# Row sums of a streamed product: a column of ones in the weights instead of added strips

## The chip, the cores and the metric

The kernel runs on one core of one Trainium2 chip. The metric is device time in microseconds (us). The kernel before took 142.11 us, the median of three runs (142.04 to 142.53).

## The reference

`r_inputs` is a float32 matrix x of 1024 x 12500, uniform in 0 to 1. `L0_rec_embeddings` is a float32 matrix E of 12500 x 64. The output is 1024 x 64:

```python
out = jnp.matmul(inputs, embeddings)              # 1024 x 64
s = jnp.sum(inputs, axis=-1, keepdims=True)       # 1024 x 1
out = jnp.where(s > 0, out / s, jnp.zeros_like(out))
```

So every one of the 1024 rows of x needs 64 products and its own sum, and the result is their quotient, or zero where the sum is not above zero. All of it is float32.

## The kernel before, in words

The host packs x transposed and E side by side into one array: 12500 rows (the contraction), each of 1024 values of x and 64 of E, padded with zeros to a whole number of rows for the last chunk. A chunk is 128 such rows on the 128 partitions. There are 98 chunks, the last one with 96 rows. They come in 29 tiles: 22 of four chunks (2176 KB each), three of two, four of one. Each tile is one DMA issued by SyncE (L121) into one of nine ring slots; from the tenth on, SyncE waits until the tile that held the slot has been multiplied and added.

**TensorE** (L131 to L171). For each chunk, E's 64 columns are the stationary weights and x's 1024 columns the moving operand, in two halves of 512. Half 0 accumulates into PSUM partitions 0 to 63 of `acc`, half 1 into partitions 64 to 127 of the same bank:

```python
mm = nc.tensor.matmul(acc[DIM * h:DIM * (h + 1), :], slot(n)[0:k, c, BATCH:WIDTH], ...
```

A float32 product is written as one call and stands in the trace as two matmuls, each with a weight load: 98 chunks x 2 halves x 2 are the 392 matmuls of L134.

**The row sums** come by two ways. In each tile of four chunks, VectorE adds the first three (L182, 3072 columns at a time, into `wide_sum`); near the end it adds chunk by chunk into `tail_sum` (L193). The fourth chunk of each tile, and at the end `wide_sum` and `tail_sum`, are multiplied on TensorE by a block of ones of 32 columns (`sum_rows`, L139 to L145): four calls, one for each group of 32 PSUM partitions, each over 256 columns of x. They accumulate in `sum_ps`.

**The end.** After the last chunk ScalarE copies `acc` to SBUF in two pieces (L226), TensorE turns it in four transposes of 128 x 128 (L170), VectorE turns the sums in blocks (L200), takes their reciprocal and a mask (L203, L204), multiplies (L213) and copies under the mask (L218), in two halves. SyncE and ScalarE store one half each.

The order of the work is written out by hand on each engine, with semaphores between them.

Of the kernel before, what the change touches and what calls it, by code (L numbers as in the profile page):

```python
# [4 lines left out]
P = 128  # L5
CHUNK_TILE = 4
BODY = 22
WIDE = 17
SIZES = [CHUNK_TILE] * BODY + [2] * 3 + [1] * 4
LAST_ROWS = 96  # L10
SLOTS = 9
ROWS_PADDED = P * (sum(SIZES) - 1) + LAST_ROWS


def rec_kernel(nc: bass.Bass, packed: bass.AP, out: bass.AP):
    fp32 = mybir.dt.float32
    u32 = mybir.dt.uint32
    ALU = mybir.AluOpType
    AX = mybir.AxisListType
# [3 lines left out]
    DIM, HALF = 64, 512  # L23
    BATCH = 2 * HALF
    WIDTH = BATCH + DIM
    QUAD = 32
    GROUPS = P // QUAD
    BLOCKS = BATCH // P
    C = CHUNK_TILE
    ADDED = C - 1  # L30
    TILES = len(SIZES)
    LAST = TILES - 1
    FLUSH_AFTER = WIDE + 1

    ctx = ExitStack()
    with ctx:  # L36
# [9 lines left out]
        ring = [sb(f"ring{i}", [P, C, WIDTH]) for i in range(SLOTS)]  # L46
        wide_sum = sb("wide_sum", [P, ADDED, BATCH])
        tail_sum = sb("tail_sum", [P, BATCH])
        ones = sb("ones", [P, QUAD])
        ident = sb("ident", [P, P])  # L50
        turned = sb("turned", [P, BLOCKS * QUAD])
        inverse = sb("inverse", [P, BLOCKS])
        positive = sb("positive", [P, BLOCKS], u32)
        acc_sb = sb("acc_sb", [P, HALF])
        scaled = sb("scaled", [P, BLOCKS, DIM])
        result = sb("result", [P, BLOCKS, DIM])

        acc = ps("acc", [P, HALF])
        sum_ps = ps("sum_ps", [P, 512])[:, 0:BLOCKS * QUAD]
        flip = [ps(f"flip{f}", [P, 512])[:, 0:HALF // 2] for f in range(2)]  # L60

        landed = [sem(f"landed{i}") for i in range(SLOTS)]
        multiplied = sem("multiplied")
        wide_added = sem("wide_added")
        tail_added = sem("tail_added")
# [4 lines left out]
        product_ready = sem("product_ready")  # L70
        sums_ready = sem("sums_ready")
        acc_copied = sem("acc_copied")
        flipped = sem("flipped")
        sums_turned = sem("sums_turned")
# [7 lines left out]
        def slot(n):  # L82
            return ring[n % SLOTS]

        def wait_landed(eng, n):
            eng.wait_ge(landed[n % SLOTS], 16 * (n // SLOTS + 1))  # L86

        def rows_of(n):
            return LAST_ROWS if n == LAST else P

        def summed_by_pe(n):
            if n < BODY:
                return C - 1
            return 1 if n in (BODY + 1, BODY + 2) else None

        def added(n):
            return [c for c in range(SIZES[n]) if c != summed_by_pe(n)] if n != LAST else []


        def wide_count(n):
            return n

        def tail_count(n):
            return sum(len(added(m)) for m in range(WIDE, n + 1)) - 1

        def wait_added(eng, n):
            if n < WIDE:
                eng.wait_ge(wide_added, wide_count(max(n, 1)))  # L110
            else:
                eng.wait_ge(tail_added, tail_count(n))

        @block.sync
        def _(sp):
            for n in range(TILES):
                if n >= SLOTS:
                    sp.wait_ge(multiplied, n - SLOTS + 1)
                    wait_added(sp, n - SLOTS)
                at, k, size = P * sum(SIZES[:n]), rows_of(n), SIZES[n]  # L120
                sp.dma_start(slot(n)[0:k, 0:size, :],  # L121
                             packed[at:at + k * size, :].rearrange("(p c) w -> p c w", c=size)
                             ).then_inc(landed[n % SLOTS], 16)
            sp.wait_ge(result_ready, 1)
            sp.dma_start(out[:, 0:HALF // 2], result[:, 0:BLOCKS // 2, :].rearrange("p j d -> p (j d)")
                         ).then_inc(stored, 16)
            sp.wait_ge(stored, 32)

        @block.tensor
        def _(pe):  # L130
            def multiply(n, c):  # L131
                k = rows_of(n)
                for h in range(2):
                    mm = nc.tensor.matmul(acc[DIM * h:DIM * (h + 1), :], slot(n)[0:k, c, BATCH:WIDTH],  # L134
                                          slot(n)[0:k, c, HALF * h:HALF * (h + 1)],
                                          start=n == 0 and c == 0, stop=n == LAST)
                return mm

            def sum_rows(x, first=False, last=False):  # L139
                k = x.shape[0]  # L140
                by_group = x.rearrange("p (h u g i) -> p g u h i", h=2, g=GROUPS, i=QUAD)
                for g in range(GROUPS):
                    mm = nc.tensor.matmul(sum_ps[QUAD * g:QUAD * (g + 1), :], ones[0:k], by_group[:, g],  # L143
                                          start=first, stop=last)
                return mm  # L145

            pe.wait_ge(ones_ready, 1)
            for n in range(LAST):
                wait_landed(pe, n)
                for c in range(SIZES[n]):  # L150
                    mm = multiply(n, c)
                c = summed_by_pe(n)
                if c is not None:
                    mm = sum_rows(slot(n)[:, c, 0:BATCH], first=n == 0)
                mm.then_inc(multiplied, 1)
                if n == FLUSH_AFTER:
                    pe.wait_ge(wide_added, wide_count(WIDE - 1))
                    for c in range(ADDED):
                        sum_rows(wide_sum[:, c, :])
            pe.wait_ge(tail_added, tail_count(LAST - 1))  # L160
            sum_rows(tail_sum[:])
            wait_landed(pe, LAST)
            multiply(LAST, 0).then_inc(product_ready, 1)
            sum_rows(slot(LAST)[0:LAST_ROWS, 0, 0:BATCH], last=True).then_inc(sums_ready, 1)
            pe.wait_ge(ident_ready, 1)
            for f in range(2):
                pe.wait_ge(acc_copied, f + 1)
                for u in range(2):
                    at = P * (2 * f + u)
                    mm = nc.tensor.transpose(flip[f][:, P * u:P * (u + 1)], acc_sb[:, at:at + P], ident[:])  # L170
                mm.then_inc(flipped, 1)  # L171

        @block.vector
        def _(dve):
            for n in range(1, WIDE):
                if n == 1:
                    wait_landed(dve, 0)
                else:
                    dve.wait_ge(wide_added, wide_count(n - 1))
                wait_landed(dve, n)  # L180
                before = slot(0)[:, 0:ADDED, 0:BATCH] if n == 1 else wide_sum[:]
                nc.vector.tensor_tensor(wide_sum[:], before, slot(n)[:, 0:ADDED, 0:BATCH],  # L182
                                        ALU.add).then_inc(wide_added, 1)
            done = 0
            for n in range(WIDE, LAST):
                wait_landed(dve, n)
                for c in added(n):
                    if n == WIDE and c == 0:
                        continue
                    if done:  # L190
                        dve.wait_ge(tail_added, done)
                    before = tail_sum[:] if done else slot(WIDE)[:, 0, 0:BATCH]
                    nc.vector.tensor_tensor(tail_sum[:], before, slot(n)[:, c, 0:BATCH],  # L193
                                            ALU.add).then_inc(tail_added, 1)
                    done += 1

            dve.wait_ge(sums_ready, 1)
            nc.vector.transpose(turned[:], sum_ps).then_inc(sums_turned, 1)  # L200
            dve.wait_ge(sums_turned, 1)
            sums = turned[:].rearrange("p (j q) -> p j q", q=QUAD)[:, :, 0]
            nc.vector.reciprocal(inverse[:], sums).then_inc(scale_ready, 1)  # L203
            nc.vector.tensor_scalar(positive[:], sums, 0.0, None, ALU.is_gt).then_inc(scale_ready, 1)  # L204

            def over_block(t, b):
                return t[:, b].unsqueeze(2).broadcast_to((P, BLOCKS // 2, DIM))

            dve.wait_ge(scale_ready, 2)
            parts = [slice(0, BLOCKS // 2), slice(BLOCKS // 2, BLOCKS)]  # L210
            for f, b in enumerate(parts):
                dve.wait_ge(flipped, f + 1)
                nc.vector.tensor_tensor(scaled[:, b, :], flip[f].rearrange("p (j d) -> p j d", d=DIM),  # L213
                                        over_block(inverse, b), ALU.mult).then_inc(scaled_ready, 1)
# [46 lines left out]
```

## Time and profile before

| what | value |
|---|---|
| median of three runs | 142.11 us |
| the profiled execution's own time | 141.97 us |
| its span, first to last instruction | 140.2 us |
| TensorE matmul busy | 109.0 us (78%), 628 matmuls |
| TensorE weight loads busy | 31.9 us (23%) |
| VectorE busy | 81.6 us (58%) |
| ScalarE, GpSimd busy | 1.9 and 1.2 us |
| read from HBM | 54.45 MB, 390 GB/s over the span |
| chain that ended last | DMA 85%, TensorE 8%, VectorE 4% |

The span is what the profile covers; the profiled execution took 1.77 us more than that. Busy time of TensorE counts a matmul from its start to its modelled end, and several are in flight at once, so the starts of the matmuls tell more than their durations. The chain follows the work back from the last instruction: at each step to what released it.

### The profile page before, as it was taken

Reading aid. Unit: us, or ns where it says so; the run is one execution under the profiler, and the core shown is the slowest. Engines: PE = TensorE matmul, PEld = TensorE weight load, DVE = VectorE, ACT = ScalarE, POOL = GpSimd, SP = SyncE. Lnnn points to the kernel's source line nnn. Section 1 sums busy time; section 2 is a strip of 40 time slices with the busy share of each in tenths; the row PEclk is TensorE's granted clock in tenths of the full one; section 3 lists DMA queues with packets and bytes.
Section 4 is the critical chain, followed back from the end, with each engine's and each line's share of the span. In section 5 each row is a group of like instructions: output and inputs, shape, how many; then the busy total and the mean of one; then the engine's idle time right before and its main releaser. Section 6 shows DMA issues by size and latency. Waiting matters only on the chain.

```text
span 140.2 us, 1419 instructions
## 1 busy us (share of the span) xinstructions
PE 109.0 (78%) x628; PEld 31.9 (23%) x628; DVE 81.6 (58%) x44; ACT 1.9 (1%) x3; POOL 1.2 (1%) x8
## 2 busy tenths in 40 slices
PE   0019999979779878878878977977979977999880
PEld 0003222312212312312321321321323321232120
DVE  0000747746746846846845945945655955998633
ACT  3000000000000000000000000000000000000010
POOL 3000000000000000000000000000000000000000
PEclk9999999999999999999999999999999999999997
DMA  5999999999999999999999999999999999999302
GB/s 149 407 447 417 432 437 427 442 412 442 417 432 432 422 437 422 417 442 422 427 432 422 442 422 417 437 417 447 417 417 447 412 442 395 420 417 381 93 0 75
DMA packets 4438, 54.81 MB, mean 391 GB/s; under 512 B 496, under 2 KB 752, under 8 KB 1232
## 3 DMA queue, kind: packets, MB, share of 16 engines
q1 hardware_dynamic: 4288, 54.59, 92.7%
q10 hardware_dynamic: 144, 0.13, 0.3%
q8 instruction: 5, 0.08, 0.2%
q14 instruction: 1, 0.01, 0.0%
HBM read 54.45 MB, written 0.26 MB: 390 GB/s over the span
## 4 chain that ended last, share of the span: by engine, by line
DMA 85%; PE 8%; DVE 4%; issue 1%; SPq 0%; DVEq 0%
DMA ring<-in_packed_dram 85%; PE acc L134 6%; DVE wide_sum L182 2%; PE sum_ps L143 2%; DVE tail_sum L193 1%; PE flip L170 0%; DVE scaled L213 0%; DVE result L218 0%; SPq L121 0%; DVEq L36 0%; DVE positive L204 0%; DVEq L86 0%; SPq L110 0%
## 5 line engine op out<-in xcount | busy, mean ns | idle before, releaser
L134 PE MATMUL acc<-ring 128*64 128x512 f32 x392 | 92.7, 614 | 27.1 <-DMA ring<-in_packed_dram 27.1
L182 DVE TENSOR_TENSOR wide_sum<-wide_sum,ring 128x3072 f32<-128x3072 f32 x15 | 50.4, 3358 | 27.6 <-DMA ring<-in_packed_dram 27.6
L134 PEld LDWEIGHTS acc<-ring 128*64 128x64 f32 x392 | 26.6, 140 | 81.9 <-issue 54.0
L193 DVE TENSOR_TENSOR tail_sum<-tail_sum,ring 128x1024 f32<-128x1024 f32 x20 | 24.5, 1225 | 9.6 <-DMA ring<-in_packed_dram 8.9
L143 PE MATMUL sum_ps<-ring,ones 128*32 128x256 f32 (+1 forms) x200 | 16.0, 391 | 0.0
L182 DVE TENSOR_TENSOR wide_sum<-ring 128x3072 f32<-128x3072 f32 x1 | 3.4, 3358 | 15.0 <-DMA ring<-in_packed_dram 15.0
L143 PEld LDWEIGHTS sum_ps<-ring,ones 128*32 128x32 f32 (+1 forms) x200 | 3.9, 108 | 20.3 <-issue 20.3
L226 ACT COPY acc_sb<-acc 128x256 f32<-128x256 f32 x2 | 0.6, 376 | 133.2 <-PE acc L134 133.2
L193 DVE TENSOR_TENSOR tail_sum<-ring 128x1024 f32<-128x1024 f32 x1 | 1.2, 1226 | 1.8 <-DMA ring<-in_packed_dram 1.8
L200 DVE STREAM_TRANSPOSE turned<-sum_ps 128x256 f32<-128x256 f32 x1 | 0.5, 451 | 2.3 <-PE sum_ps L143 2.3
L143 PE MATMUL sum_ps<-wide_sum,ones 128*32 128x256 f32 x24 | 1.5, 379 | 0.0
L226 ACT ACT_TABLE_LOAD x1 | 1.3, 1283 | 0.7 <-PEq L253 0.7
L143 PEld LDWEIGHTS sum_ps<-wide_sum,ones 128*32 128x32 f32 x24 | 0.8, 110 | 0.5
L143 PE MATMUL sum_ps<-tail_sum,ones 128*32 128x256 f32 x8 | 0.6, 391 | 0.2 <-DVE tail_sum L193 0.2
L213 DVE TENSOR_TENSOR scaled<-flip,inverse 128x256 f32<-128x256 f32 x2 | 0.8, 420 | 0.0
L218 DVE COPY_PREDICATED result<-positive,scaled 128x256 f32<-128x256 uint32 x2 | 0.8, 436 | 0.0
L170 PE MATMUL flip<-ident,acc_sb 128*128 128x128 f32 x4 | 0.6, 280 | 0.0
L235 POOL MEMSET result<- 128x512 f32 x1 | 0.5, 528 | 0.0
L170 PEld LDWEIGHTS flip<-ident,acc_sb 128*128 128x128 f32 x4 | 0.4, 142 | 0.5 <-issue 0.4
L143 PEld LDWEIGHTS sum_ps<-tail_sum,ones 128*32 128x32 f32 x8 | 0.2, 108 | 1.1 <-DVE tail_sum L193 1.1
L237 POOL TENSOR_SCALAR_AFFINE_SELECT ident<-ident 128x128 f32<-128x128 f32 x1 | 0.3, 293 | 0.0
L203 DVE RECIPROCAL inverse<-turned 128x8 f32<-128x8 f32 x1 | 0.2, 203 | 0.0
(7 smaller groups left out, 0.8 us busy)
## 6 DMA issues: line engine op xcount, KB each, us to landing
ring<-in_packed_dram SPq DMA_DIRECT2D x22, 2176.0 KB, 42.1
ring<-in_packed_dram SPq DMA_DIRECT2D x3, 1088.0 KB, 37.3
ring<-in_packed_dram SPq DMA_DIRECT2D x3, 544.0 KB, 27.3
ring<-in_packed_dram SPq DMA_DIRECT2D x1, 408.0 KB, 19.8
out_dram<-result SPq DMA_DIRECT2D x1, 128.0 KB, 1.8
out_dram<-result ACTq DMA_DIRECT2D x1, 128.0 KB, 1.8
```

What stands on the lines that cost most here:

```text
L134: mm = nc.tensor.matmul(acc[DIM * h:DIM * (h + 1), :], slot(n)[0:k, c, BATCH:WIDTH], slot(n)[0:k, c, HALF * h:HALF * (h + 1)], start=n == ...
L143: mm = nc.tensor.matmul(sum_ps[QUAD * g:QUAD * (g + 1), :], ones[0:k], by_group[:, g], start=first, stop=last)
L170: mm = nc.tensor.transpose(flip[f][:, P * u:P * (u + 1)], acc_sb[:, at:at + P], ident[:])
L182: nc.vector.tensor_tensor(wide_sum[:], before, slot(n)[:, 0:ADDED, 0:BATCH], ALU.add).then_inc(wide_added, 1)
L193: nc.vector.tensor_tensor(tail_sum[:], before, slot(n)[:, c, 0:BATCH], ALU.add).then_inc(tail_added, 1)
L200: nc.vector.transpose(turned[:], sum_ps).then_inc(sums_turned, 1)
L203: nc.vector.reciprocal(inverse[:], sums).then_inc(scale_ready, 1)
L213: nc.vector.tensor_tensor(scaled[:, b, :], flip[f].rearrange("p (j d) -> p j d", d=DIM), over_block(inverse, b), ALU.mult).then_inc(scaled ...
L218: nc.vector.copy_predicated(result[:, b, :], over_block(positive, b), scaled[:, b, :]).then_inc(result_ready, 1)
L226: nc.scalar.copy(acc_sb[:, half], acc[:, half]).then_inc(acc_copied, 1)
L235: nc.gpsimd.memset(result[:], 0.0).then_inc(result_zeroed, 1)
L237: nc.gpsimd.affine_select(out=ident[:], in_=ident[:], compare_op=ALU.not_equal, fill=1.0, base=0, pattern=[[-1, P]], channel_multiplier=1) ...
```

## The change

E gets one more column, all ones, held in SBUF only: each ring buffer has 4 x 65 columns of weights behind its x columns, and GpSimd writes ones into the last four of them once, at the start. The host packs a tile as all x columns of its chunks and then E's, with the chunk index innermost, so that a chunk's weights are every fourth element (every second or every one in the smaller tiles). The product of a half then has 65 rows, row 64 the row sums. The two halves go to two PSUM banks, both from partition 0. `sum_rows`, `wide_sum`, `tail_sum`, all of VectorE's additions and the block-wise turn of the sums go. The ring has seven slots for the 22 tiles of four chunks; the seven small tiles have buffers of their own and are issued without a wait. At the end ScalarE copies half 0 and VectorE half 1, TensorE turns them in eight blocks of 65 x 128, and VectorE divides straight from the turned blocks. The last chunk has 84 rows.

```diff
-    ADDED = C - 1
-    FLUSH_AFTER = WIDE + 1
+    M = DIM + 1
+    parts, _ = layout()
...
-        ring = [sb(f"ring{i}", [P, C, WIDTH]) for i in range(SLOTS)]
+        ring = [sb(f"ring{i}", [P, C * (BATCH + M)]) for i in range(SLOTS)]
+        edge = [sb(f"edge{i}", [P, c * (BATCH + M)]) for i, c in enumerate(EDGE)]
...
-        acc = ps("acc", [P, HALF])
+        acc = [ps(f"acc{h}", [P, 512])[0:M, :] for h in range(2)]
+        flip = [ps(f"flip{h}", [P, 512])[:, 0:4 * M] for h in range(2)]
...
             for n in range(TILES):
-                if n >= SLOTS:
+                _, rows, width, at = parts[n]
+                if SLOTS <= n < BODY:
                     sp.wait_ge(multiplied, n - SLOTS + 1)
-                    wait_added(sp, n - SLOTS)
...
-            for n in range(LAST):
+            for n in range(TILES):
+                chunks, rows, _, _ = parts[n]
                 wait_landed(pe, n)
+                buf = tile(n)[0:rows, :]
+                for c in range(chunks):
+                    weights = buf[:, chunks * BATCH:chunks * (BATCH + M)].rearrange("p (m c) -> p m c", c=chunks)
+                    for h in range(2):
+                        at = c * BATCH + h * HALF
+                        mm = nc.tensor.matmul(acc[h], weights[:, :, c], buf[:, at:at + HALF],
+                                              start=n == 0 and c == 0, stop=n == LAST)
+                        if n == LAST:
+                            mm.then_inc(product_ready[h], 1)
+                if n < BODY:
+                    mm.then_inc(multiplied, 1)
             pe.wait_ge(ident_ready, 1)
+            for h in range(2):
+                pe.wait_ge(copied[h], 1)
+                for u in range(4):
+                    mm = nc.tensor.transpose(flip[h][:, M * u:M * (u + 1)], acc_sb[h][:, P * u:P * (u + 1)], ident[:])
+                mm.then_inc(turned[h], 1)
...
         def _(dve):
-            for n in range(1, WIDE):
...
+            dve.wait_ge(product_ready[1], 1)
+            nc.vector.tensor_copy(acc_sb[1][:], acc[1]).then_inc(copied[1], 1)
+            for h in range(2):
+                js = slice(4 * h, 4 * h + 4)
+                by_block = flip[h].rearrange("p (j m) -> p j m", m=M)
+                sums, products = by_block[:, :, DIM], by_block[:, :, 0:DIM]
+                dve.wait_ge(turned[h], 1)
+                nc.vector.reciprocal(inverse[:, js], sums).then_inc(scale_ready, 1)
+                nc.vector.tensor_scalar(positive[:, js], sums, 0.0, None, ALU.is_gt).then_inc(scale_ready, 1)
+                dve.wait_ge(scale_ready, 2 * h + 2)
+                nc.vector.tensor_tensor(scaled[:, js, :], products,
+                                        inverse[:, js].unsqueeze(2).broadcast_to((P, 4, DIM)), ALU.mult
+                                        ).then_inc(scaled_ready, 1)
+                dve.wait_ge(scaled_ready, h + 1)
+                nc.vector.copy_predicated(result[:, js, :],
...
         def _(act):
-            act.wait_ge(product_ready, 1)
+            act.wait_ge(product_ready[0], 1)
+            nc.scalar.copy(acc_sb[0][:], acc[0]).then_inc(copied[0], 1)
...
         def _(pool):
-            nc.gpsimd.memset(ones[:], 1.0).then_inc(ones_ready, 1)
+            for i, c in enumerate(EDGE):
+                nc.gpsimd.memset(edge[i][:, c * (BATCH + DIM):c * (BATCH + M)], 1.0)
+            for i in range(SLOTS):
+                mm = nc.gpsimd.memset(ring[i][:, C * (BATCH + DIM):C * (BATCH + M)], 1.0)
+            mm.then_inc(ones_ready, 1)
```

## Rows read from the trace of the kernel before

**Rows 1.** The page's 40 slices: TensorE's clock in tenths, and GB/s.

```profile
PEclk9999999999999999999999999999999999999997
GB/s 149 407 447 417 432 437 427 442 412 442 417 432 432 422 437 422 417 442 422 427 432 422 442 422 417 437 417 447 417 417 447 412 442 395 420 417 381 93 0 75
```

**Rows 2.** Chain that ended last, in order of time: start us, us, what.

```profile
1.17 13.76 DMA ring<-in_packed_dram
...
107.63 24.54 DMA ring<-in_packed_dram
```

**Rows 3.** The costliest groups: busy us, mean ns of one, idle before.

```profile
L134 PE MATMUL acc<-ring 128*64 128x512 f32 x392 | 92.7, 614 | 27.1 <-DMA ring<-in_packed_dram 27.1
L182 DVE TENSOR_TENSOR wide_sum<-wide_sum,ring 128x3072 f32<-128x3072 f32 x15 | 50.4, 3358 | 27.6 <-DMA ring<-in_packed_dram 27.6
...
L193 DVE TENSOR_TENSOR tail_sum<-tail_sum,ring 128x1024 f32<-128x1024 f32 x20 | 24.5, 1225 | 9.6 <-DMA ring<-in_packed_dram 8.9
```

**Rows 4.** Timeline (start us, us), TensorE, one tile, windows from 56.5 that end later.

```profile
56.60 0.65 PE L134 MATMUL acc<-ring 128*64 128x512 f32 x2 [0.97 <-DMA ring<-in_packed_dram]
...
56.60 1.08 PE L134 MATMUL acc<-ring 128*64 128x512 f32 x4 [0.97 <-DMA ring<-in_packed_dram]
...
56.60 1.51 PE L134 MATMUL acc<-ring 128*64 128x512 f32 x6 [0.97 <-DMA ring<-in_packed_dram]
...
56.60 3.65 PE L134 MATMUL acc<-ring 128*64 128x512 f32 x16 [0.97 <-DMA ring<-in_packed_dram]
```

**Rows 5.** The same for that tile's sums, windows from 60.1.

```profile
60.19 0.42 PE L143 MATMUL sum_ps<-ring,ones 128*32 128x256 f32 x4
...
60.19 0.64 PE L143 MATMUL sum_ps<-ring,ones 128*32 128x256 f32 x8
```

**Rows 6.** The same for the first tile, windows from 9.8.

```profile
9.90 1.12 PE L134 MATMUL acc<-ring 128*64 128x512 f32 x2 [9.90 <-DMA ring<-in_packed_dram]
...
9.90 1.97 PE L134 MATMUL acc<-ring 128*64 128x512 f32 x4 [9.90 <-DMA ring<-in_packed_dram]
...
9.90 6.33 PE L134 MATMUL acc<-ring 128*64 128x512 f32 x16 [9.90 <-DMA ring<-in_packed_dram]
```

**Rows 7.** Timeline, TensorE: two tiles of two chunks, without sums between them.

```profile
123.09 3.65 PE L134 MATMUL acc<-ring 128*64 128x512 f32 x16
```

**Rows 8.** SyncE's issues of L121: durations in ns, first and last start us.

```profile
L121 SPq DMA_DIRECT2D ring<-in_packed_dram x29: 328/328/1363, 0.7 to 113.1; - x29
```

**Rows 9.** Groups of weight loads (PEld) of 64 and of 32 columns.

```profile
L134 PEld LDWEIGHTS acc<-ring 128*64 128x64 f32 x392 | 26.6, 140 | 81.9 <-issue 54.0
...
L143 PEld LDWEIGHTS sum_ps<-ring,ones 128*32 128x32 f32 (+1 forms) x200 | 3.9, 108 | 20.3 <-issue 20.3
```

**Rows 10.** Timeline of the end, from 132.

```profile
132.22 1.08 PE L134 MATMUL acc<-ring 128*64 128x512 f32 x4 [0.60 <-DMA ring<-in_packed_dram]
...
134.05 1.08 PE L134 MATMUL acc<-ring 96*64 96x512 f32 x4
...
135.18 0.65 ACT L226 COPY acc_sb<-acc 128x256 f32<-128x256 f32 x2 [133.16 <-PE acc L134]
...
135.69 0.63 PE L170 MATMUL flip<-ident,acc_sb 128*128 128x128 f32 x4
...
136.25 0.20 DVE L203 RECIPROCAL inverse<-turned 128x8 f32<-128x8 f32 x1
...
136.53 0.76 DVE L213 TENSOR_TENSOR scaled<-flip,inverse 128x256 f32<-128x256 f32 x2
137.20 0.77 DVE L218 COPY_PREDICATED result<-positive,scaled 128x256 f32<-128x256 uint32 x2
```

**Rows 11.** Groups of the end: mean ns of one.

```profile
L213 DVE TENSOR_TENSOR scaled<-flip,inverse 128x256 f32<-128x256 f32 x2 | 0.8, 420 | 0.0
L218 DVE COPY_PREDICATED result<-positive,scaled 128x256 f32<-128x256 uint32 x2 | 0.8, 436 | 0.0
```

**Rows 12.** The transposes of L170: min/median/max ns, first and last start us.

```profile
L170 PE MATMUL flip<-ident,acc_sb x4: 272/272/303, 135.7 to 136.1; 128*128 128x128 f32 x4
```

More of the change, by code:

```diff
@@ L5, with layout @@
 P = 128
+BUCKETS = 12500
+BATCH = 1024
+DIM = 64
+HALF = BATCH // 2
 CHUNK_TILE = 4
 BODY = 22
[L8 to L12, printed above, removed]
+SLOTS = 7
+EDGE = [2, 2, 2, 1, 1, 1, 1]
+LAST_ROWS = BUCKETS % P
+def layout():
+    parts, at = [], 0
+    sizes = [CHUNK_TILE] * BODY + EDGE
+    for i, c in enumerate(sizes):
+        rows, width = LAST_ROWS if i == len(sizes) - 1 else P, c * (BATCH + DIM)
+        parts.append((c, rows, width, at))
+        at += rows * width
+    return parts, at
 def rec_kernel(nc: bass.Bass, packed: bass.AP, out: bass.AP):
@@ L18, in rec_kernel @@
     ALU = mybir.AluOpType
[L19 to L28, printed above, removed]
+    M = DIM + 1
     C = CHUNK_TILE
-    ADDED = C - 1
-    TILES = len(SIZES)
+    parts, _ = layout()
+    TILES = len(parts)
     LAST = TILES - 1
-    FLUSH_AFTER = WIDE + 1
     ctx = ExitStack()
@@ L44, in sem @@
             return ctx.enter_context(nc.semaphore(name))
-        ring = [sb(f"ring{i}", [P, C, WIDTH]) for i in range(SLOTS)]
[L47 to L56, printed above, removed]
-        acc = ps("acc", [P, HALF])
-        sum_ps = ps("sum_ps", [P, 512])[:, 0:BLOCKS * QUAD]
-        flip = [ps(f"flip{f}", [P, 512])[:, 0:HALF // 2] for f in range(2)]
+        ring = [sb(f"ring{i}", [P, C * (BATCH + M)]) for i in range(SLOTS)]
+        edge = [sb(f"edge{i}", [P, c * (BATCH + M)]) for i, c in enumerate(EDGE)]
+        ident = sb("ident", [M, M])
+        acc_sb = [sb(f"acc_sb{h}", [M, HALF]) for h in range(2)]
+        inverse = sb("inverse", [P, 8])
+        positive = sb("positive", [P, 8], u32)
+        scaled = sb("scaled", [P, 8, DIM])
+        result = sb("result", [P, 8, DIM])
+        acc = [ps(f"acc{h}", [P, 512])[0:M, :] for h in range(2)]
+        flip = [ps(f"flip{h}", [P, 512])[:, 0:4 * M] for h in range(2)]
         landed = [sem(f"landed{i}") for i in range(SLOTS)]
-        multiplied = sem("multiplied")
-        wide_added = sem("wide_added")
-        tail_added = sem("tail_added")
+        edge_landed = [sem(f"edge_landed{i}") for i in range(len(EDGE))]
         ones_ready = sem("ones_ready")
@@ L69, in rec_kernel @@
         result_zeroed = sem("result_zeroed")
[L70 to L74, printed above, removed]
+        multiplied = sem("multiplied")
+        product_ready = [sem(f"product_ready{h}") for h in range(2)]
+        copied = [sem(f"copied{h}") for h in range(2)]
+        turned = [sem(f"turned{h}") for h in range(2)]
         scale_ready = sem("scale_ready")
@@ L80, in rec_kernel, with tile @@
         block = ctx.enter_context(nc.Block())
-        def slot(n):
-            return ring[n % SLOTS]
+        def tile(n):
+            return ring[n % SLOTS] if n < BODY else edge[n - BODY]
         def wait_landed(eng, n):
[L86 to L93, printed above, removed]
             if n < BODY:
[L95 to L110, printed above, removed]
+                eng.wait_ge(landed[n % SLOTS], 16 * (n // SLOTS + 1))
             else:
-                eng.wait_ge(tail_added, tail_count(n))
+                eng.wait_ge(edge_landed[n - BODY], 16)
         @block.sync
@@ L116, in _ @@
             for n in range(TILES):
-                if n >= SLOTS:
+                _, rows, width, at = parts[n]
+                if SLOTS <= n < BODY:
                     sp.wait_ge(multiplied, n - SLOTS + 1)
-                    wait_added(sp, n - SLOTS)
[L120 to L123, printed above, removed]
+                sp.dma_start(tile(n)[0:rows, 0:width],
+                             packed[at:at + rows * width].rearrange("(p w) -> p w", w=width)
+                             ).then_inc(landed[n % SLOTS] if n < BODY else edge_landed[n - BODY], 16)
             sp.wait_ge(result_ready, 1)
-            sp.dma_start(out[:, 0:HALF // 2], result[:, 0:BLOCKS // 2, :].rearrange("p j d -> p (j d)")
-                         ).then_inc(stored, 16)
+            sp.dma_start(out[:, 0:4 * DIM], result[:, 0:4, :].rearrange("p j d -> p (j d)")).then_inc(stored, 16)
             sp.wait_ge(stored, 32)
@@ L130, in _ @@
         def _(pe):
[L131 to L145, printed above, removed]
@@ L147, in _ @@
             pe.wait_ge(ones_ready, 1)
-            for n in range(LAST):
+            for n in range(TILES):
+                chunks, rows, _, _ = parts[n]
                 wait_landed(pe, n)
[L150 to L164, printed above, removed]
-            pe.wait_ge(ident_ready, 1)
[L166 to L171, printed above, removed]
+                buf = tile(n)[0:rows, :]
@@ L173, in _ @@
+                if n < BODY:
+                    mm.then_inc(multiplied, 1)
+            pe.wait_ge(ident_ready, 1)
+            for h in range(2):
[3 more added lines that the diff above has]
+                mm.then_inc(turned[h], 1)
         @block.vector
         def _(dve):
-            for n in range(1, WIDE):
[L176 to L195, printed above, removed]
@@ L199, in _ @@
[L199 to L214, printed above, removed]
-            dve.wait_ge(result_zeroed, 1)
-            for f, b in enumerate(parts):
-                dve.wait_ge(scaled_ready, f + 1)
-                nc.vector.copy_predicated(result[:, b, :], over_block(positive, b),
-                                          scaled[:, b, :]).then_inc(result_ready, 1)
+            dve.wait_ge(product_ready[1], 1)
@@ new lines, in _ @@
+            nc.vector.tensor_copy(acc_sb[1][:], acc[1]).then_inc(copied[1], 1)
+            dve.wait_ge(result_zeroed, 1)
+            for h in range(2):
[11 more added lines that the diff above has]
+                nc.vector.copy_predicated(result[:, js, :],
+                                          positive[:, js].unsqueeze(2).broadcast_to((P, 4, DIM)),
+                                          scaled[:, js, :]).then_inc(result_ready, 1)
@@ L221, in _ @@
         @block.scalar
         def _(act):
-            act.wait_ge(product_ready, 1)
-            for f in range(2):
-                half = slice(HALF // 2 * f, HALF // 2 * (f + 1))
-                nc.scalar.copy(acc_sb[:, half], acc[:, half]).then_inc(acc_copied, 1)
+            act.wait_ge(product_ready[0], 1)
+            nc.scalar.copy(acc_sb[0][:], acc[0]).then_inc(copied[0], 1)
             act.wait_ge(result_ready, 2)
-            act.dma_start(out[:, HALF // 2:HALF], result[:, BLOCKS // 2:BLOCKS, :].rearrange("p j d -> p (j d)")
+            act.dma_start(out[:, 4 * DIM:8 * DIM], result[:, 4:8, :].rearrange("p j d -> p (j d)")
@@ L248 @@
     emb = _np.asarray(inputs["L0_rec_embeddings"])
-    packed = _np.zeros((ROWS_PADDED, x.shape[0] + emb.shape[1]), dtype=x.dtype)
-    packed[:x.shape[1], :x.shape[0]] = x.T
-    packed[:x.shape[1], x.shape[0]:] = emb
+    parts, total = layout()
+    packed = _np.zeros(total, dtype=x.dtype)
+    k = 0
+    for chunks, rows, width, at in parts:
+        to = packed[at:at + rows * width].reshape(rows, width)
+        xs = x[:, k:k + rows * chunks].T.reshape(chunks, rows, -1).transpose(1, 0, 2)
+        es = emb[k:k + rows * chunks].reshape(chunks, rows, -1).transpose(1, 2, 0)
+        to[:, :chunks * BATCH] = xs.reshape(rows, -1)
+        to[:, chunks * BATCH:] = es.reshape(rows, -1)
+        k += rows * chunks
     nc = _bacc.Bacc("TRN2", target_bir_lowering=False, num_devices=1)
```

8 lines of the change are left out of this document (4 added, 4 removed).

## The prediction, made before the changed kernel was run

> **What bounds the kernel now.** I read the page first: TensorE is busy for 78% of the span, while the bytes per second stand near 420 GB/s from the second slice to the 37th [rows 1]. Then the chain that ended last: from 1.17 us to 132.17 us (107.63 + 24.54) it is nearly all DMA [rows 2]. The groups agree: the matmuls of L134 stood idle 27.1 us for the ring's transfers, VectorE's additions 27.6 us [rows 3]. So the input stream is the bound. A tile of four chunks is 2176 KB (2.23 MB), which at 0.425 MB/us is 5.24 us [rows 1]; TensorE spends 3.65 us on its product [rows 4] and 0.64 us on its sums [rows 5]. TensorE has about one microsecond of slack per tile, not more. What matters is what the change does to those 3.65 us.
>
> **How the product runs today.** Windows that end later and later show the starts: two matmuls in 0.65 us, four in 1.08 us, six in 1.51 us [rows 4]. They come in pairs, and each further pair costs 0.43 us. Two matmuls that fill 0.65 us together, while one of them lasts 0.614 us on average [rows 3], run at the same time. Of which two is a pair made? The sums answer it: four begin together and four follow 0.22 us later (0.42 against 0.64 us) [rows 5]. There the call covers a quarter of the output partitions, and four run at once; in L134 the call covers a half, and two run at once. The number in flight is the number of column groups that the output partitions make, so the two of a pair are half 0 (partitions 0 to 63) and half 1 (64 to 127) of one chunk, side by side in the array. The step also scales with the columns: 512 for 0.43 us, 256 for 0.22 us. So one matmul of 512 columns occupies its part of the array for 0.43 us, and a chunk costs two steps, 0.86 us, because its halves share them.
>
> **The product after.** 65 weight columns don't fit in half the array, and both halves now write from partition 0, so nothing can stand beside them. All 392 matmuls (98 x 2 x 2, the same number) go one after another at 0.43 us each: 1.72 us a chunk, 6.88 us a tile of four against 5.24 us for its transfer. TensorE becomes the bound. That the same rate holds when the whole width is used is seen at the transposes, the only 128-wide matmuls here: four of 128 columns in 0.63 us, of which the last lasts 0.272, so three steps take 0.36, 0.12 each [rows 10, 12], against 0.11 by scaling 0.43 to 128 columns. Bounds of the step: from below 0.427 (two cycles a column at 2.4 GHz, which the rounded 0.43 may be), from above 0.48 (the transposes' 0.12 scaled to 512 columns, 0.05 x 384 = 19 us more). The nearest row is the 0.43 itself, with the same columns and the same operands, and I take it. A whole tile agrees: 3.65 is 0.65 + 7 x 0.43 = 3.66.
>
> The start: the first tile lands at 9.90 us, and its first eight pairs take until 16.23 us, with a step of 0.85 us (1.97 - 1.12) instead of 0.43 [rows 6]. That is TensorE at 1.2 GHz before it goes to 2.4, although the clock line of the page shows 9 throughout [rows 1]; it had been idle until then. The first tile is the same size and is issued first, and after the change TensorE is as busy from 9.90 on, so I take the same stretch: eight matmuls are done by 16.23 us, in place of eight pairs. 392 - 8 = 384 are left, x 0.43 = 165.1, and the last one ends at 181.3 us. If the faster clock came one microsecond sooner or later, that would move the end by half a microsecond.
>
> Gaps between tiles: I take none. Two tiles with no sums between them run in 3.65 us as one block of 16 [rows 7], the same as one tile [rows 4]; the 29 waits for landings are met long before. The second tile has landed by 14.93 us [rows 2], and it is wanted only when the 16th matmul ends, 16.23 + 8 x 0.43 = 19.7 us. After that each tile gains 1.6 us on TensorE, until the ring is full. If every boundary did cost 0.05 us (the first step of a tile is 0.48 if 3.65 is 0.59 + 6 x 0.43 + 0.48), it would be 1.4 us more.
>
> **What is removed.** VectorE's additions (50.4 + 24.5 us and two single ones [rows 3]) hold slots and nothing else; with TensorE the bound, the slots are freed by TensorE anyway, so they are worth nothing. The 25 groups of sums and the flush cost TensorE 0.64 us each at most, about 18 us in all, and the DMA's waiting hid all but the last ones. They are gone from a TensorE that now needs 168 us for products: the sum above already has none. Their end is saved: between 132.22 and 135.70 us stood the last addition and two groups of sums.
>
> **Ring of seven.** SyncE issues the DMAs of L121 from 0.7 to 113.1 us [rows 8], held by free slots. With seven, a slot comes free every 6.88 us and its refill, 5.24 us of stream, has six tiles of products, 41 us, to arrive in. The seven small tiles wait for no slot. Nothing is late; if the ring were too short the cost would be a TensorE wait, and the bound on that from above is small. GpSimd's 14 small memsets come before 9.9 us, before TensorE's first use; they cost nothing unless they take eight microseconds.
>
> **The end.** From the last matmul's end, T = 181.3. ScalarE's copy of half 0 starts when half 0's last matmul ends, 0.86 before T; two pieces of 256 took 0.65 [rows 10], so it is done by T. TensorE turns half 0 from T on: 0.63 for four [rows 10], hidden behind VectorE. VectorE copies half 1: an addition costs (3358 - 1225)/2048 = 1.04 ns a column [rows 3], so one of 512 columns is 0.42 [rows 11] + 256 x 1.04 = 0.69, from T + 0.05 to T + 0.74. Then VectorE does half 0: reciprocal and mask to the multiply's start 0.28 (136.53 - 136.25), multiply 0.42, 0.04 between, masked copy 0.44 [rows 10, 11]: 1.18. Half 1 was turned meanwhile (T + 0.8 + 0.65), so 1.18 again: result at T + 3.1. Before, both halves took 1.72 from the reciprocal on. From the last result to the end of the span it was 140.2 - 137.97 = 2.2 us; the same stores follow. Span 181.3 + 3.1 + 2.2 = 186.6 us. The profiled execution took 1.77 more than its span: 188.4 us against its 141.97. The median before lies 0.14 above that execution, which I leave inside the range. A strided read of the sums in PSUM could cost some tenths more, an overlap of the two halves save as much.
>
> **One term that no row shows: the strided weights.** In the big tiles a chunk's 65 weights lie four elements apart. A load of 64 packed columns takes 0.140 us, one of 32 takes 0.108 [rows 9]; it runs beside the matmul ahead, so it costs nothing up to 0.43 us. From below it is worth nothing; from above I price four times the load, 0.56 us: 0.13 over the step on 352 matmuls, 46 us. I take nothing, because the load has to be three times slower before it shows.
>
> The Trainium skill (SBUF — State Buffer, Door 1: The DMA port swizzle) says that SBUF is read in lines of 16 bytes and that each access which crosses to a new line pays a penalty; four float32 are one line, so here each weight is in a new one. Of a packed load only the 0.140 us are seen, and no run so far has a strided one. That rule is what the second rival below stands for.
>
> **The rivals.**
> (1) The pair is not two halves but the two parts of one float32 product, and halves already run one after another. Then 65 columns cost what 64 do, a tile stays at 3.65 us, and the stream remains the bound. For it: nothing in a row names the half. Against it: in the sums four start together, not two [rows 5]. The time: the last tile but one is landed at 132.2 [rows 10]; 0.86 for it, 0.86 for the last, 0.16 to the end of its last matmul give T = 134.1, then 3.1 + 2.2 + 1.8: 141.2 us, 0.5% faster, perhaps 140.5 if the stream ends earlier. This is the other side; it decides if a chunk takes 0.86 us.
> (2) The weight loads are exposed by their stride: 188.4 + up to 46 = 234 us; with three and a half times (0.49 us) it is 210. Against it is the factor of three in hand.
> (3) Loads aren't hidden when all matmuls use one and the same part of the array: 392 x 0.05 (the first step's excess) gives 208 us, 392 x 0.14 gives 243 us. Against it: the transposes' steps of 0.12, with whole-width loads between them [rows 10].
>
> **How the numbers follow.** The forecast 188.4 us has 0.86. Rival 1 has 0.06, rival 2 0.04, rival 3 0.04. The forecast's own range: the step 0.427 to 0.434 gives -1.2 to +1.5, boundaries up to +1.4, the clock ±0.5, the end ±0.5: 186.0 to 191.5. That leaves out the rivals' 0.14 and little else, so it is also the range. A difference under 0.5% can't be told from none in this kernel; rival 1 lies on that edge, so 0.03 for faster and 0.03 for same, and 0.94 for slower.
>
> **What would show it.** TensorE busy without a gap from 9.9 to 181 us; two matmuls in about 1.02 us and each further one 0.43 later, none starting together; the waits for the ring only at the first tile; SyncE waiting for TensorE's products; the GB/s level at about 320. Mean duration of one matmul stays near 0.6, of a weight load near 0.14; over 0.43 there is rival 2. A chunk of 0.86 us makes the forecast wrong by rival 1. From the last matmul to the last result there should be 3.1 us.

## The result, and the profile after

The changed kernel took 187.16 us (median of four runs, 186.18 to 187.69), the kernel before 142.07 us beside it; the ratio is 1.318, with a 95% interval of 1.309 to 1.326. The profiled execution took 187.69 us, its span is 185.9. The forecast was 188.4 us in a range of 186.0 to 191.5.

The page of the changed kernel: busy time, the slices (busy tenths, clock, GB/s), and the shares of the chain that ended last.

```profile
PE 172.1 (93%) x400; PEld 74.9 (40%) x400; DVE 2.7 (1%) x9; ACT 1.9 (1%) x2; POOL 1.5 (1%) x21
...
PEclk9999999999999999999999999999999999999996
GB/s 206 438 431 423 431 434 438 431 423 423 423 434 434 431 427 423 431 431 434 427 341 382 311 292 371 341 405 429 413 53 0 0 4 0 0 0 0 0 0 56
...
PE 92%; DMA 5%; DVE 1%; issue 0%
...
L116 PE MATMUL acc<-ring 128*65 128x512 f32 x352 | 154.2, 601 | 9.6 <-DMA ring<-in_packed_dram 9.6
L116 PEld LDWEIGHTS acc<-ring 128*65 128x65 f32 x352 | 68.7, 195 | 94.2 <-issue 94.2
```

What SyncE's DMA issues waited for (us in total, times, longest):

```profile
SPq L98 <- PE acc L116: 105.8, 15, 14.5
```

The chain was nearly all DMA [rows 2]; it is now 92% TensorE. The idle time ahead of the ring's matmuls was 27.1 us [rows 3] and is 9.6 us, the one wait for the first tile. The number of matmuls of the product is the same, 352 from the ring and 40 from the small tiles, and the mean duration of one hardly changed: 601 ns against 614 [rows 3]. So the loss is not in the durations. What changed is how many run at once. All but the last of the stream is through after 29 slices (135 us), and TensorE works on for another 46 us. SyncE, which feeds the ring, waited 105.8 us for TensorE's products.

The timeline of TensorE in the changed kernel, from windows that open at 60 us and end later and later; then a window from 60 to 150 us, and one over the first tiles.

```profile
59.70 0.59 PE L116 MATMUL acc<-ring 128*65 128x512 f32 x1
...
59.70 1.02 PE L116 MATMUL acc<-ring 128*65 128x512 f32 x2
...
59.70 1.45 PE L116 MATMUL acc<-ring 128*65 128x512 f32 x3
...
59.70 90.72 PE L116 MATMUL acc<-ring 128*65 128x512 f32 x211
...
9.56 6.96 PE L116 MATMUL acc<-ring 128*65 128x512 f32 x9 [9.56 <-DMA ring<-in_packed_dram]
```

Before, 0.65 us held two matmuls and every 0.43 us brought two more [rows 4]. Now 0.59 us holds one and every 0.43 us brings one. Over 90 us there are 210 steps in 90.72 - 0.59 us: 0.4292 us each, with no tile boundary to be seen.

The chain of the changed kernel, in order of time (start us, us, what):

```profile
0.73 8.69 DMA ring<-in_packed_dram
...
9.56 171.34 PE acc L116 x392
180.90 0.03 issue
180.93 0.36 DVE acc_sb L132
181.28 0.25 issue
181.53 0.17 DVE inverse L140
...
183.30 0.45 DVE result L147
```

One piece of 171.34 us holds all 392 matmuls. The timeline has VectorE's copy of half 1 whole:

```profile
180.93 0.69 DVE L132 COPY acc_sb<-acc 65x512 f32<-65x512 f32 x1 [180.93 <-PE acc L116]
```

### The profile page after: what moved, and what is told of

It is laid out like the page before. It is cut to its first block, busy times and chain, and to the rows that moved or that the text cites. A ratio compares the mean times of both kernels' runs of the same rounds, so it can differ in the third digit from the quotient of the medians.

```text
span 185.9 us, 893 instructions
## 1 busy us (share of the span) xinstructions
PE 172.1 (93%) x400; PEld 74.9 (40%) x400; DVE 2.7 (1%) x9; ACT 1.9 (1%) x2; POOL 1.5 (1%) x21
## 4 chain that ended last, share of the span: by engine, by line
PE 92%; DMA 5%; DVE 1%; issue 0%
PE acc L116 92%; DMA ring<-in_packed_dram 5%; DVE result L147 0%; DVE scaled L143 0%; DVE acc_sb L132 0%; DVE inverse L140 0%; DVE positive L141 0%
## 5 line engine op out<-in xcount | busy, mean ns | idle before, releaser
L116 PE MATMUL acc<-ring 128*65 128x512 f32 x352 | 154.2, 601 | 9.6 <-DMA ring<-in_packed_dram 9.6
L116 PEld LDWEIGHTS acc<-ring 128*65 128x65 f32 x352 | 68.7, 195 | 94.2 <-issue 94.2
L116 PE MATMUL acc<-edge 128*65 128x512 f32 (+1 forms) x40 | 17.3, 592 | 0.0
L116 PEld LDWEIGHTS acc<-edge 128*65 128x65 f32 (+1 forms) x40 | 5.5, 139 | 11.6 <-issue 11.6
L132 DVE COPY acc_sb<-acc 65x512 f32<-65x512 f32 x1 | 0.7, 686 | 180.9 <-PE acc L116 180.9
L154 ACT COPY acc_sb<-acc 65x512 f32<-65x512 f32 x1 | 0.6, 582 | 178.1 <-PE acc L116 178.1
L126 PE MATMUL flip<-ident,acc_sb 65*128 65x65 f32 x8 | 0.9, 234 | 0.4 <-DVE acc_sb L132 0.4
L126 PEld LDWEIGHTS flip<-ident,acc_sb 65*128 65x128 f32 x8 | 0.6, 141 | 1.3 <-issue 0.8
```

The lines of the kernel that those rows point to most:

```text
L116: mm = nc.tensor.matmul(acc[h], weights[:, :, c], buf[:, at:at + HALF], start=n == 0 and c == 0, stop=n == LAST)
L126: mm = nc.tensor.transpose(flip[h][:, M * u:M * (u + 1)], acc_sb[h][:, P * u:P * (u + 1)], ident[:])
L132: nc.vector.tensor_copy(acc_sb[1][:], acc[1]).then_inc(copied[1], 1)
L154: nc.scalar.copy(acc_sb[0][:], acc[0]).then_inc(copied[0], 1)
```

## Experiments

**Width or place?** The changed kernel with 64 weight columns, both halves still from partition 0 (no column of ones; it divides by the first product, so its output is not the result):

```diff
-    M = DIM + 1
+    M = DIM
...
-                sums, products = by_block[:, :, DIM], by_block[:, :, 0:DIM]
+                sums, products = by_block[:, :, 0], by_block[:, :, 0:DIM]
...
```

> The changed kernel with 64 weight columns instead of 65: no column of ones, so the sums are left out and it divides by the first product instead. Both halves still write from PSUM partition 0. My theory (what matters is that both halves stand in the same part of the array, not the 65th column as such): matmuls one after another at 0.43 us, 392 of them, 186 to 187 us, within 0.5% of the changed kernel. Rival (the width over 64 alone costs it, TensorE puts two 64-wide products side by side wherever they write): pairs, the stream is the bound, 140 to 142 us.

Measured: 187.02 us (four runs), ratio to the kernel before 1.320 (1.315 to 1.324). Its timeline of TensorE, as above:

```profile
59.49 1.02 PE L115 MATMUL acc<-ring 128*64 128x512 f32 x2
...
59.49 90.72 PE L115 MATMUL acc<-ring 128*64 128x512 f32 x211
```

The same 211 matmuls in the same 90.72 us. Taking away the 65th column and leaving the halves where they are gives nothing back. The reverse, 65 columns with the halves side by side, can't be built: it would need 130 output partitions, and there are 128.

**The other half moved.** The same, with half 1 in partitions 64 to 127 of its own bank, and an identity to match:

```diff
-        acc = [ps(f"acc{h}", [P, 512])[0:M, :] for h in range(2)]
+        acc = [ps(f"acc{h}", [P, 512])[DIM * h:DIM * (h + 1), :] for h in range(2)]
...
```

> As the run before (64 weight columns, sums left out), but half 1 writes PSUM partitions 64 to 127 of its own bank. My theory: two matmuls start together, a chunk costs 0.86 us, TensorE waits for the ring again, the last product ends about 134.1 us and the whole takes 140.5 to 141.5 us. Rival (something else of the change costs the 45 us: the two banks, the strided weights, the ring of seven): it stays at 186 us, or anywhere above 145.

Measured: 141.09 us (ten runs), ratio 0.997 (0.995 to 0.999). Its page (groups of L115) and its timeline:

```profile
L115 PE MATMUL acc<-ring 128*64 128x512 f32 x352 | 85.4, 631 | 37.3 <-DMA ring<-in_packed_dram 37.3
L115 PEld LDWEIGHTS acc<-ring 128*64 128x64 f32 x352 | 33.9, 198 | 88.0 <-DMA ring<-in_packed_dram 53.5
```

```profile
51.46 0.71 PE L115 MATMUL acc<-ring 128*64 128x512 f32 x2 [1.39 <-DMA ring<-in_packed_dram]
...
51.46 1.14 PE L115 MATMUL acc<-ring 128*64 128x512 f32 x4 [1.39 <-DMA ring<-in_packed_dram]
...
51.46 3.72 PE L115 MATMUL acc<-ring 128*64 128x512 f32 x16 [1.39 <-DMA ring<-in_packed_dram]
56.66 3.71 PE L115 MATMUL acc<-ring 128*64 128x512 f32 x16 [1.48 <-DMA ring<-in_packed_dram]
...
131.55 2.07 PE L115 MATMUL acc<-edge 128*64 128x512 f32 x8 [0.49 <-DMA edge<-in_packed_dram]
```

Two matmuls stand in the first 0.71 us and two more come 0.43 us later, and a tile of 16 takes 3.72 us with a wait for the stream behind it, close to the 3.65 us before [rows 4]. The last two runs differ in the partitions of one half and its turn at the end; that is worth 45.9 us. The ring of seven, the two banks, the strided weights and the new end are in both, so none of them is the cause. The runs move the output partitions; that it is the columns of the array under them which run side by side is the prediction's reading, and no run parts the two.

The Trainium skill (TensorEngine Tiling (Array Packing), Performance Considerations) gives 2x column tiling for 64 weight columns. The trace agrees for halves in partitions of their own, with 0.43 us for two matmuls; 64 columns in the same partitions took 0.43 us for each one.

This run has a second use. It computes no row sums at all, and is only 0.3% faster than the kernel before. That bounds what a cheaper way of making the sums could have won with this ring and this end.

**The strided weights.** The changed kernel with each chunk's 65 columns in a row (the ones come with the transfer):

```diff
-                    weights = buf[:, chunks * BATCH:chunks * (BATCH + M)].rearrange("p (m c) -> p m c", c=chunks)
+                    weights = buf[:, chunks * BATCH:chunks * (BATCH + M)].rearrange("p (c m) -> p m c", c=chunks)
...
```

> The changed kernel with its weights packed (each chunk's 65 columns in a row, the ones brought by the transfer, 0.1% more bytes). My theory: a weight load falls from 0.195 to 0.14 us and the time stays within 0.5% of the changed kernel, since a load has 0.43 us of cover. Rival (a strided load takes something from the matmul beside it): the step of the matmuls falls under 0.429 us and the time by over 1 us.

And with the weights taken from x's columns at a distance of 15 elements (products and sums are of the wrong operand):

```diff
-                    weights = buf[:, chunks * BATCH:chunks * (BATCH + M)].rearrange("p (m c) -> p m c", c=chunks)
+                    weights = buf[:, 0:M * 15].rearrange("p (m c) -> p m c", c=15)
```

> The changed kernel with the weights read 15 elements apart (60 bytes), out of x's columns: products and sums are of the wrong operand, the work is the same. If the load slows with the distance, from 0.195 us at four elements, in proportion to it, it passes 0.43 us and the time rises to over 200 us. If a load only pays for each element being in a line of its own, it stays at 0.195 us and the time at 187 us. I expect the second.

Measured: 186.83 us (four runs, ratio 1.319) packed, and 186.93 us (one run) at 15 elements. Groups of weight loads on the page, first packed, then at 15:

```profile
L115 PEld LDWEIGHTS acc<-ring 128*65 128x65 f32 x352 | 48.9, 139 | 112.7 <-issue 103.3
```

```profile
L116 PEld LDWEIGHTS acc<-ring 128*65 128x65 f32 x352 | 67.8, 193 | 94.3 <-issue 94.3
```

And TensorE's timeline of the packed one:

```profile
59.71 90.72 PE L115 MATMUL acc<-ring 128*65 128x512 f32 x211
...
9.38 7.14 PE L115 MATMUL acc<-ring 128*65 128x512 f32 x12 [9.38 <-DMA ring<-in_packed_dram]
```

The changed kernel has one more distance in it: in the small tiles of two chunks the weights lie two elements apart. The loads of those tiles (min/median/max ns, first and last start us):

```profile
L116 PEld LDWEIGHTS acc<-edge x24: 138/139/141, 163.6 to 173.4; 128*65 128x65 f32 x24
```

The load costs 139 ns packed and at two elements, 195 ns at four, 193 ns at fifteen. So two elements apart are free, four are not, and from four to fifteen the price doesn't grow. It is paid under a matmul and shows nowhere in the product: 90.72 us again. The span of the packed one is 184.6 us against 185.9, and the second row says where that is from: by 16.52 us (9.38 + 7.14) 12 matmuls had ended, against 9 in the changed kernel (9.56 + 6.96). TensorE went from the 0.85 us step to the 0.43 us step earlier in that execution. Three matmuls more are 1.29 us. So the rival's fall of a microsecond is in this span, but not for the rival's reason: the step did not change. The medians, 186.83 and 187.16 us, are 0.3 us apart.

**What VectorE's additions had cost.** The kernel before without them and without the products of `wide_sum` and `tail_sum` (the sums then hold every fourth chunk only):

```diff
-                    wait_added(sp, n - SLOTS)
...
-                if n == FLUSH_AFTER:
-                    pe.wait_ge(wide_added, wide_count(WIDE - 1))
-                    for c in range(ADDED):
-                        sum_rows(wide_sum[:, c, :])
-            pe.wait_ge(tail_added, tail_count(LAST - 1))
-            sum_rows(tail_sum[:])
...
-            for n in range(1, WIDE):
...
```

> The kernel before with VectorE's additions and the products of wide_sum and tail_sum left out (the sums then hold every fourth chunk only). My theory: the additions stood beside the stream and only the last one and its sums were on the path. What goes at the end is the last addition's 1.24 us less what TensorE still needs for the products there: 132.2 + 0.86 for the last tile but one, 0.86 + 0.57 for the last, so the sums end near 134.6 instead of 135.7 and the time falls by about 1.1 us, to 0.5 to 1% under the kernel before. Rival (VectorE's reads and writes of 3072 columns slow the stream or hold slots): the stream itself ends earlier, 2 us or more are won.

Measured: 141.08 us, ratio 0.993 (0.990 to 0.996). The end of its TensorE timeline, and the weight load of the last tile but one:

```profile
129.76 3.91 PE L133 MATMUL acc<-ring 128*64 128x512 f32 x16
...
131.60 0.20 PEld L133 LDWEIGHTS acc<-ring 128*64 128x64 f32 x4 [0.79 <-DMA ring<-in_packed_dram]
...
133.60 0.64 PE L142 MATMUL sum_ps<-ring,ones 96*32 96x256 f32 x8
```

The last sums end at 134.24 instead of 135.70. Not all of that is the missing addition: the last tile but one starts at 131.60, before it was 132.22 [rows 10]. Whether the stream ends 0.6 us earlier because of the missing additions or by the spread between executions (141.13 to 142.59 us for the kernel before beside this run) is not shown. The medians are 0.67 us apart, less than the 1.1 expected for the end alone; so some 79 us of VectorE's work beside the stream cost next to nothing, as the prediction had them.

**One matmul for two.** The changed kernel with its matmuls on the upper two bytes of each value, of x and of the weights, read in place as bfloat16 (reduced precision):

```diff
-                    weights = buf[:, chunks * BATCH:chunks * (BATCH + M)].rearrange("p (m c) -> p m c", c=chunks)
+                    weights = buf.bitcast(mybir.dt.bfloat16).rearrange("p (w t) -> p w t", t=2)[
+                        :, chunks * BATCH:chunks * (BATCH + M), 1].rearrange("p (m c) -> p m c", c=chunks)
...
+                    high = buf.bitcast(bf16).rearrange("p (w t) -> p w t", t=2)[:, :, 1]
...
-                        mm = nc.tensor.matmul(acc[h], weights[:, :, c], buf[:, at:at + HALF],
+                        mm = nc.tensor.matmul(acc[h], weights[:, :, c], high[:, at:at + HALF],
```

> The changed kernel with its matmuls on the upper two bytes of each value (read as bfloat16 in place, so precision is left out), 65 weight columns, ones column and all. My theory: one matmul in place of two and a step of about 0.216 us, so a chunk takes 0.43 us instead of 1.72; the stream is the bound again and the time is 139.5 to 141 us, the column of ones costing nothing. At the 1.2 GHz step of 0.43 a chunk is 0.86 and the stream is still the bound. Rival (the price is not the float32 rate but the width, or the strided reads cost more in halves): over 145 us.

Measured: 140.66 us, ratio 0.991 (0.988 to 0.994). The page (clock in tenths, a group) and the timeline:

```profile
PEclk9999995555996986986986856855579755579975
...
L119 PE MATMUL acc<-ring 128*65 128x512 bf16 x176 | 67.9, 550 | 54.6 <-DMA ring<-in_packed_dram 54.6
```

```profile
50.85 3.59 PE L119 MATMUL acc<-ring 128*65 128x512 bf16 x8 [3.10 <-DMA ring<-in_packed_dram]
...
56.07 2.09 PE L119 MATMUL acc<-ring 128*65 128x512 bf16 x8 [1.62 <-DMA ring<-in_packed_dram]
...
131.21 0.64 PE L119 MATMUL acc<-edge 128*65 128x512 bf16 x2 [0.90 <-DMA edge<-in_packed_dram]
132.19 0.64 PE L119 MATMUL acc<-edge 84*65 84x512 bf16 x2 [0.35 <-DMA edge<-in_packed_dram]
```

Here the column of ones and its 65 columns, one after another, cost nothing. A product is one matmul in place of two (176 from the ring against 352). The eight of a tile take 2.09 us in the tile from 56.07 us, at a granted clock of 1.00, and 3.59 us in the one from 50.85 us, after a wait of 3.10 us, at a granted clock of 0.54, the 1.2 GHz level; either is under the stream's 5.24 us. It is the only version that kept the sums and beat the kernel before, and it pays for that with precision. So the idea of the change is not bad as such: it doubles the product's time on TensorE, and the product in float32 had 3.65 of the stream's 5.24 us already.

**A shorter end for the kernel before.** Its last four tiles summed by TensorE straight from the ring, and `tail_sum` multiplied after tile 25:

```diff
+            if n >= DIRECT:
+                return 0
...
+                if n == DIRECT:
+                    pe.wait_ge(tail_added, tail_count(DIRECT - 1))
+                    sum_rows(tail_sum[:])
...
```

> The kernel before with its last four tiles of one chunk summed by TensorE straight from the ring and tail_sum multiplied earlier, beside the tile 25. My theory: after the last tile but one lands at 132.2 us TensorE needs 0.86 + 0.57 + 0.86 + 0.57, sums ready near 135.1 instead of 135.7, 0.4 to 0.6 us won: 0.3 to 0.4% faster than the kernel before. Rival (TensorE is not ready when the last tiles land, the four groups of sums pile up): no gain or a loss of up to 0.6 us.

Measured: 143.08 us, ratio 1.009 (1.005 to 1.012): slower, the rival and more. The end of its timeline:

```profile
129.79 1.08 PE L137 MATMUL acc<-ring 128*64 128x512 f32 x4
130.80 0.64 PE L146 MATMUL sum_ps<-ring,ones 128*32 128x256 f32 x8
131.25 0.61 PE L146 MATMUL sum_ps<-tail_sum,ones 128*32 128x256 f32 x8
131.80 1.08 PE L137 MATMUL acc<-ring 128*64 128x512 f32 x4
...
133.38 1.08 PE L137 MATMUL acc<-ring 128*64 128x512 f32 x4
...
134.95 1.08 PE L137 MATMUL acc<-ring 96*64 96x512 f32 x4
135.96 0.64 PE L146 MATMUL sum_ps<-ring,ones 96*32 96x256 f32 x8
```

TensorE has no gap left: the product of the last tile but one begins at 133.38 us, not at 132.22 [rows 10], and the sums end at 136.60 instead of 135.70. My expectation counted only what follows the landing at 132.2 us. Ahead of it the kernel before leaves TensorE idle for 0.60 us [rows 10], and the edit puts three groups of sums there (tile 25, `tail_sum`, tile 26), some 1.65 us. 1.65 - 0.60, and the 0.11 us by which the product of tile 25 already starts later than before, are the 1.16 by which this product begins later. A further 0.22 us of the span lies between the reciprocal and the multiply (0.50 us against 0.28); its cause is open. It is the change's own mistake in small: work moved to TensorE where TensorE had no time.

## Why the prediction was right, point by point

- **The step and its count.** 392 matmuls at 0.43 us, one after another, was the forecast; 0.4292 us is what 210 steps show. The upper bound of 0.48 was far off. It scaled three steps of the transposes to 512 columns; why those gave 0.12 each is not shown.
- **The pair is two halves.** Rival 1, that they are the parts of one product, is excluded by the second experiment: with the same number of matmuls, only the output partitions of one half decide whether two run at once.
- **The start.** I took 9.90 us for the first landing, it was 9.56; and eight matmuls done by 16.23 us, where nine were done by 16.52. That the faster step comes at a time of its own was allowed at half a microsecond; between the profiled executions of the changed kernel and the packed one it moved the span by about a microsecond. That allowance was too small, though the range held.
- **The last matmul** was forecast to end at 181.3 us and ended at 180.90: 0.3 us from the step (384 x 0.0008), the rest from the start.
- **The end.** 3.1 us were forecast from there to the last result, 2.85 measured (183.75 - 180.90). The term that was too large is the handover between VectorE's instructions: the reciprocal of half 0 starts at 181.53, before the copy of half 1, begun at 180.93 and 0.69 long, has ended, and from it to the reciprocal of half 1 it is 1.06 us, not 1.18. The copy itself was sized right (0.69).
- **The stores and what lies around the span**: 2.15 us after the last result, 1.8 us around the span, against 2.2 and 1.77.
- **The strided load** was the term without a row. It costs 0.055 us more, 40%, against a cover of a factor of three; nothing was taken, rightly. The rule cited there (the Trainium skill, SBUF — State Buffer, Door 1: The DMA port swizzle) has each access that crosses to a new line of 16 bytes pay a penalty. The trace agrees: at four and at fifteen elements each weight is in a new line, and the loads take 195 and 193 ns; at two elements every second one is, and they take 139 ns, as packed.
- **Rival 3**, loads exposed when all matmuls use one part of the array, is excluded: 195 ns or 139 ns of load, the step is 0.4292 us in both.
- **VectorE's additions** were costed at nothing beside the stream, which the fifth experiment bears out. Only the last of them was on the path before, and the forecast had dropped it with the old end.
- **Two readings missed.** The mean weight load was to stay near 0.14 us; it is 0.195 in the tiles of four chunks. And the stream was to run level at about 320 GB/s. It ran at some 430 GB/s for 20 slices and ended at 135 us: the ring lets it run ahead of TensorE, and only after 93 us does the rate fall (341, 382, 311, 292 GB/s). The time hangs on neither.

## What to carry to other kernels

Before widening a product, look at how many matmuls start together: here both halves in the same output partitions, which 65 columns force and 64 do not, halve TensorE's rate, while the mean duration of a matmul stays the same. A kernel that is bound by its stream has on each engine only the difference between the stream's time per tile and the engine's (5.24 against 3.65 + 0.64 us), and work moved there is free up to that and costs in full beyond it; that holds for the last microseconds by themselves. And first bound the gain: leave the work out and time it. Here that was worth 0.3% with the changed ring and end and no sums at all, and 0.7% in the kernel before with VectorE's part of them left out.

## What the runs showed of the hardware

- A float32 weight load of 65 columns takes 139 ns packed and with its columns 2 elements apart, 195 ns with 4 and 193 ns with 15.
- Two products of 64 columns in two PSUM banks run at once when their partitions differ, and one after another when they are the same: the bank doesn't decide it.
- The page's clock row reads 9 in the first slices of the changed kernel, where the step of the first matmuls (0.85 us) is twice the later one (0.43); only the starts show it. In the bfloat16 run, where TensorE waited 54.6 us in all for the ring, the row does show it, 5 to 9.
